# Attention with a softmax offset on one NeuronCore: scores from f32r parts on 64-row tiles, with a new order of banks and steps

## The chip, the cores and the metric

The program runs on one core of a Trainium2 chip. The metric is the device time of one execution in microseconds (us): 1390.99 us for the kernel before (median of 3 runs, 1390.61 to 1391.22). A core has TensorE (PE in the profile; PEld is its weight load), VectorE (DVE), ScalarE (ACT), GpSimd (POOL) and SyncE (SP), which issues the DMAs here. They run side by side and meet at semaphores.

## The reference

One layer on 4 sequences of 1024 tokens with 128 channels: attention with 16 heads of 8 channels and a distance bias, then a mixture of 64 experts; each is followed by a residual and a layer norm. All data is float32.

```
qkv    = x @ W_qkv.T + b_qkv                       # B=4, S=1024, H=16, Hd=8
scores = einsum('bhqd,bhkd->bhqk', q, k) / sqrt(8)
bias   = -slopes[h] * |pos_k - pos_q|              # slopes fall by 2**-0.5 a head
probs  = softmax(scores + bias)
x      = layernorm(x + (probs @ v) @ W_out.T + b_out)
shared = silu(x @ Ws_up) @ Ws_down                 # 64 hidden
w      = top-8 of x @ centroids.T + expert_biases, by sigmoid, normalised
routed = sum over the 64 experts of w[e] * silu(x @ W_up[e]) @ W_down[e]
x      = layernorm(x + shared + routed)
```

## The kernel before

**Stages.** (1) Projection of q, k and v from a transposed x. (2) Attention. (3) Layer norm and the choice of experts. (4) Experts, in two halves of 2048 tokens. The change is in stages 1 and 2.

**Scores as one matmul.** Attention goes by groups: a group is 4 heads of one sequence, 16 groups in all. q and k are each split into 3 bfloat16 parts whose sum is the float32 value. The parts are written to DRAM (`parts_to_dram`, L366 and L371) and read back several times over into two stacks, `q_stack` and `k_stack` (`load_stack`, L391 and L396): 72 partitions hold the 9 products of parts, 48 hold the distance bias, 3 hold the negated row maximum. One bfloat16 matmul over up to 128 partitions then gives a block of exact scores. There are 3 buffers of stacks.

**Two passes.** Pass A finds the row maximum. A tile is 128 queries by 1024 keys of one head: two matmuls of 512 columns (L535) into a slot of `ring_a`, which has two slots of two banks. VectorE adds the correction near the diagonal and takes the maximum in one custom instruction over 1024 columns (L1001); a 0.08 us instruction behind it writes the result. A group has 32 tiles. The maxima are split into parts, transposed by TensorE, copied, and sent by DMA into the last rows of `q_stack` (L409). Pass B computes the scores transposed, 128 keys by 512 queries, with the maximum already subtracted (L648), into one of the two banks of `ring_b`. ScalarE applies the exponential (L863) into `probs`. GpSimd multiplies the diagonal blocks (L1297). TensorE multiplies by v with a column of ones for the sum (L605), in full float32, the four heads in four column groups of 32 of the array, accumulated in `ring_u`. After 8 key blocks ScalarE copies the accumulator (L854), TensorE transposes it (L587), VectorE divides.

**Order.** It is written out by hand. A step is one key block of pass B for 4 heads; a group has 16 steps, so there are 256. TensorE's program for a step is: scores of heads 0 and 1, probs times v of the step two before, scores of heads 2 and 3, then two tiles of pass A of the next group (4 matmuls). Transposes of maxima and of outputs take a turn in `ring_a`. Each score matmul waits until the exponential of two score matmuls before has emptied its bank:

```
                        n = s * HG + h
                        if not (first and n < 2):
                            pe.wait_ge(exp_done, i * STEPS * HG + n - 1)
```

Pass A of the whole first group, 32 tiles, runs ahead of step 0, with the rest of the projections between its tiles. The last 16 steps have no tile beside them; the output projection takes their place (L544, L550).

**Start.** SP's queue loads x, the constants and the stacks' constant rows; then, for the first sequence, it writes the parts to DRAM, waits for them (L386) and reads the stacks. For the later sequences, ScalarE and GpSimd make the parts in three buffers of `part_sb` while pass A of group 0 runs, and SP writes them out in turn.

Of the kernel before, what the change touches and what calls it, by code (L numbers as in the profile page):

```python
# [28 lines left out]
T = B * S  # L29
# [4 lines left out]
NPART = 3  # L34
ROWS_QK = NPART * NPART * HD
ROWS_BIAS = 2 * NQT * NPART
ROW_MAX = ROWS_QK + ROWS_BIAS
BETA = 48.0
STEPS = 2 * NQT
LAG = 2  # L40
NP_SLOTS = 4
TILES = NQT * HG
PARTS_OUT = (16 * 2 * NPART, 16 * NPART)
LOADS = 5
# [4 lines left out]
def host_constants():  # L49

    bf16 = mybir.dt.np(mybir.dt.bfloat16)

    def parts(v):
        out, rest = [], v.astype(np.float32)
        for _ in range(NPART):
            p = rest.astype(bf16)
            out.append(p)
            rest = rest - p.astype(np.float32)
        return out
# [3 lines left out]
    k_rows = np.zeros((H // HG, 128 - ROWS_QK, HG, S), bf16)  # L63
    q_rows = np.zeros((128 - ROWS_QK, HG, S), bf16)
    for j in range(NQT):
        side = np.sign(j - pos // 128).astype(np.float32)
        here = (pos // 128 == j).astype(np.float32)
        for c in range(NPART):
            q_rows[NPART * j + c] = here
            q_rows[NPART * (NQT + j) + c] = here * (pos - 128 * j)  # L70
        for h in range(H):
            s = slopes[h]
            line = np.where(side == 0, -BETA * s, side * s * (pos - 128 * j).astype(np.float32)).astype(np.float32)
            for c, (a, b) in enumerate(zip(parts(line), parts(-side * s))):
                k_rows[h // HG, NPART * j + c, h % HG] = a
                k_rows[h // HG, NPART * (NQT + j) + c, h % HG] = b
    k_rows[:, ROWS_BIAS:ROWS_BIAS + NPART] = 1.0
# [3 lines left out]
    for e in range(E):  # L81
# [3 lines left out]
        "k_rows": k_rows.reshape(H // HG, 128 - ROWS_QK, HG * S),  # L85
        "q_rows": q_rows.reshape(128 - ROWS_QK, HG, 2, S // 2).transpose(0, 2, 1, 3).reshape(-1, HG * S),
        "corr_add": corr.astype(np.float32),
# [3 lines left out]
        "ident16": np.eye(128).astype(bf16),  # L91
# [4 lines left out]
def build(nc, a, out):  # L96
# [4 lines left out]
    with ctx:  # L101
# [10 lines left out]
        q_parts = nc.dram_tensor("q_parts", [NPART, NG, HD, HG * S], bf16)  # L112
        k_parts = nc.dram_tensor("k_parts", [NG, NPART, HD, HG * S], bf16)
# [3 lines left out]
        x1 = sb("x1", [128, NT, D])  # L117
        ident32 = sb("ident32_sb", [128, 128])
        ident16 = sb("ident16_sb", [128, 128], bf16)
# [15 lines left out]
        q_stack = sb1("q_stack", [128, 3, HG * S], bf16)  # L135
        k_stack = sb1("k_stack", [128, 3, HG * S], bf16)
# [7 lines left out]
        row_max = sb1("row_max", [128, 2, 16])  # L144
        max_rest = sb1("max_rest", [128, 16])
        max_parts = sb1("max_parts", [128, 2, NPART, 16], bf16)
        max_rows = sb1("max_rows", [NPART * 16, 2, 128], bf16)
        rden = sb1("rden", [128, 2, 4, HG, 1])
        w_qkv = sb1("w_qkv", [128, 3 * D])
        b_q = sb1("b_q", [128, 2])  # L150
        b_qs = sb1("b_qs", [128, 2])
        b_v = sb1("b_v", [128, D])
        part_sb = sb1("part_sb", [128, 3, NPART, S], bf16)

# [3 lines left out]
        rest = flat[:, T + 2 * S:T + 4 * S].rearrange("p (a b) -> p a b", a=2)  # L158
# [41 lines left out]
        ring_b = ps("ring_b", [128, 2, 512])  # L200
        ring_u = ps("ring_u", [128, 2, 512])


        ld_first = sem("ld_first")
        ld_const = sem("ld_const")
# [6 lines left out]
        rest_d = sem("rest_d")  # L212
        rest_p = sem("rest_p")
        mid = sem("mid")
# [5 lines left out]
        stacked = sem("stacked")  # L220
        corr_ld = [sem(f"corr_ld{h}") for h in range(HG)]
        a_full = sem("a_full")
        a_free = sem("a_free")
        dve_chain = sem("dve_chain")
        max_split = sem("max_split")
        max_in = sem("max_in")
        st_full = sem("st_full")
        exp_done = sem("exp_done")
# [53 lines left out]
        LD_CONST = 12 * 16  # L282
# [5 lines left out]
        def ring_step(s, first, last):  # L288

            e = []  # L290
            if s == 2:
                e.append(("max", 1))
            if s == 3 and not first:
                e.append(("u", 1))
            if s == 10 and not last:
                e.append(("max", 0))
            if s == 11:
                e.append(("u", 0))
            if not last:
                e += [("tile", 2 * s), ("tile", 2 * s + 1)]  # L300
            elif 4 <= s < 11:

                e += [("at", c) for c in [s - 4] if c < 6] + [("pr", c) for c in [s - 5] if c >= 0]
            elif s == 12:
                e.append(("at", 6))
            elif s == 13:
                e.append(("pr", 6))
            return e

        def ring_list(first, last):  # L310
            return [x for s in range(STEPS) for x in ring_step(s, first, last)]

        FULL = len(ring_list(False, False))
        START = TILES + 1
        MAX_AT = 20

        def ring_base(i, first):

            return START if first else START - 1 + i * FULL

        def base_slot(first):
            return (START if first else START - 1) % 2

# [1076 lines left out]
```

## Time and profile before

| | |
|---|---|
| median of 3 runs | 1390.99 us |
| profiled execution, span from first to last instruction | 1389.4 us |
| TensorE busy (matmuls) | 1270.6 us, 91% |
| TensorE weight loads | 579.9 us, 42% |
| VectorE busy | 1082.1 us, 78% |
| ScalarE busy | 939.0 us, 68% |
| GpSimd busy | 384.9 us, 28% |
| DMA | 57.95 MB, mean 42 GB/s |
| granted TensorE clock, mean | 0.969 of 2.4 GHz |

The profile gives no device time of the profiled execution itself beyond its span, which is 1.6 us under the median of the runs. Matmuls are pipelined: the profile's duration of one (0.38 us for 512 columns) holds its way through the array, and the next begins before it ends. So TensorE's busy share says little; what counts is the distance from one matmul's start to the next.

### The profile page before, as it was taken

How to read it: one execution, taken by the hardware profiler on the slowest of the kernel's cores; microseconds unless marked ns; L12 is line 12 of the kernel's file. 1: busy time of each engine (PE TensorE's matmuls, PEld its weight loads, DVE VectorE, ACT ScalarE, POOL GpSimd, SP SyncE). 2: the span in 40 equal slices, each digit the busy share in tenths (PEclk: the TensorE clock that was granted, in tenths of full speed). 3: DMA queues.
4: the chain of work that ended last, by engine and by line, in shares of the span. 5: the costliest groups of instructions: out<-in, count | busy, mean ns of one | idle time of the engine just before them, and what ended most of it. 6: DMA issues, size and time to landing. Idle time of an engine off the chain costs nothing. (4 is left out here: it accounts for less than half of the span.)

```text
span 1389.4 us, 22512 instructions
## 1 busy us (share of the span) xinstructions
PE 1270.6 (91%) x6440; PEld 579.9 (42%) x6440; DVE 1082.1 (78%) x2127; ACT 939.0 (68%) x1710; POOL 384.9 (28%) x471
## 2 busy tenths in 40 slices
PE   2379999999999999999999999669999998999995
PEld 1132223222222322232232234347777775677774
DVE  1288888888888888888888885577887878878777
ACT  2157777777777777777777777756666677666665
POOL 2164321231132123113212311343333332333330
PEclk7699999999999999999999999969999999999998
DMA  8244101110110110111011000001001000100111
GB/s 198 83 140 129 42 19 54 52 27 36 52 40 21 55 52 25 39 53 37 24 55 50 12 2 1 14 1 29 24 24 28 24 24 15 28 24 24 28 38 47
DMA packets 48970, 57.95 MB, mean 42 GB/s; under 512 B 14810, under 2 KB 43354, under 8 KB 45402
## 3 DMA queue, kind: packets, MB, share of 16 engines
q1 hardware_dynamic: 48898, 57.04, 13.6%
q8 instruction: 39, 0.64, 0.2%
q14 instruction: 33, 0.27, 0.1%
HBM read 48.24 MB, written 8.39 MB: 41 GB/s over the span
## 5 line engine op out<-in xcount | busy, mean ns | idle before, releaser
L1001 DVE CUSTOM_DVE_ANT_0 junk<-ring_a,corr_add_sb 128x1024 bf16<-128x1024 f32 x512 | 610.0, 1221 | 146.5 <-PE ring_a L535 146.5
L863 ACT ACTIVATE probs<-ring_b 128x512 f32<-128x512 f32 x1024 | 555.8, 595 | 214.3 <-PE ring_b L648 214.0
L535 PE MATMUL ring_a<-k_stack,q_stack 120*128 120x512 bf16 x1024 | 275.3, 382 | 62.8 <-DMA q_stack<-q_parts 42.1
L1297 POOL TENSOR_TENSOR probs<-probs,corr_mul_sb 128x512 f32<-128x512 f32 x128 | 163.7, 1279 | 593.2 <-ACT probs L863 593.2
L648 PE MATMUL ring_b<-q_stack,k_stack 128*128 128x512 bf16 x1024 | 319.0, 385 | 3.6 <-ACT probs L863 2.5
L605 PE MATMUL ring_u<-probs,v_stage 128*32 128x512 f32 x2048 | 272.7, 605 | 1.3 <-POOL probs L1297 1.3
L936 ACT ACTIVATE hid<-ring_b 128x512 f32<-128x512 f32 x264 | 158.0, 598 | 131.9 <-PE ring_b L743 131.9
L1191 DVE TENSOR_TENSOR hid_w<-ring_u,hid 128x512 f32<-128x512 f32 x256 | 177.1, 692 | 88.4 <-ACT hid L936 84.4
L648 PEld LDWEIGHTS ring_b<-q_stack,k_stack 128*128 128x128 bf16 x1024 | 80.3, 97 | 323.5 <-ACT probs L863 284.1
L1196 DVE TENSOR_TENSOR hid_lo<-hid_w,hid_hi 128x512 fp32r<-128x512 f32 x264 | 182.1, 690 | 0.1
L535 PEld LDWEIGHTS ring_a<-k_stack,q_stack 120*128 120x128 bf16 x1024 | 91.5, 97 | 191.4 <-DVE row_max L1001 46.8
L942 ACT CAST hid_hi<-hid_w 128x512 fp32r<-128x512 f32 x264 | 161.6, 612 | 4.3 <-DVE hid_w L1191 4.0
L768 PE MATMUL ring_a<-hid_hi,w_hi 128*128 128x512 f32 x256 | 147.5, 576 | 0.0
L1331 POOL CAST w_hi<-w_raw 128x128 fp32r<-128x128 f32 x128 | 53.7, 419 | 274.7 <-DMA w_sel<-in_select 153.6
L743 PE MATMUL ring_b<-x_hi,w_hi 128*128 128x512 f32 x256 | 104.2, 407 | 5.6 <-DVE hid_w L1191 4.9
L743 PE MATMUL ring_b<-x_lo,w_hi 128*128 128x512 f32 x256 | 102.1, 399 | 0.0
L743 PE MATMUL ring_b<-x_hi,w_lo 128*128 128x512 f32 x256 | 102.0, 398 | 0.0
L768 PE MATMUL ring_a<-hid_lo,w_hi 128*128 128x512 f32 x256 | 101.4, 396 | 0.0
L746 PE MATMUL ring_u<-cw_t,w_sel 128*128 128x512 f16 x256 | 100.8, 394 | 0.0
L768 PE MATMUL ring_a<-hid_hi,w_lo 128*128 128x512 f32 x256 | 100.5, 392 | 0.0
L1333 POOL TENSOR_TENSOR w_lo<-w_raw,w_hi 128x128 fp32r<-128x128 f32 x128 | 92.5, 723 | 10.3
L605 PEld LDWEIGHTS ring_u<-probs,v_stage 128*32 128x32 f32 x2048 | 40.3, 108 | 75.8 <-issue 73.6
(122 smaller groups left out, 887.2 us busy)
## 6 DMA issues: line engine op xcount, KB each, us to landing
k_stack<-k_parts SPq DMA_DIRECT2D x16, 576.0 KB
q_stack<-q_parts SPq DMA_DIRECT2D x48, 192.0 KB
w_raw<-in_w_pairs SPq DMA_DIRECT2D x64, 128.0 KB, 2.0
k_stack<-in_k_rows SPq DMA_DIRECT2D x16, 448.0 KB
corr_add_sb<-in_corr_add SPq DMA_DIRECT2D x64, 64.0 KB, 1.8
q_parts<-part_sb SPq DMA_DIRECT2D x24, 128.0 KB, 3.9
k_parts<-part_sb SPq DMA_DIRECT2D x12, 256.0 KB
probs<-in_x_t SPq DMA_DIRECT2D x4, 512.0 KB, 6.0
```

The source lines that it names most:

```text
L535: return nc.tensor.matmul(ring_a[:, slot, 512 * half:512 * half + 512], q_stack[0:ROW_MAX, ds(buf, 1), q_at(qt // 4, h, 128 * (qt % 4)):q_ ...
L605: last = nc.tensor.matmul(ring_u[32 * h:32 * h + 32, qh, :], v_stage[:, kt, h, :], probs[:, s % NP_SLOTS, h, :], start=kt == 0, stop=kt == ...
L648: nc.tensor.matmul(ring_b[:, h % 2, :], k_stack[:, ds(buf, 1), h * S + 128 * kt:h * S + 128 * kt + 128].rearrange("p a s -> p (a s)"), q_s ...
L743: last = nc.tensor.matmul(ring_b[:, q % 2, :], w, x[:, tok:tok + 512], start=m == 0, stop=m == 2)
L768: last = nc.tensor.matmul(acc[:, q, :], w, h[:, q, :], start=start and m == 0, stop=stop and m == 2)
L863: nc.scalar.activation(probs[:, s % NP_SLOTS, h, :], ring_b[:, h % 2, :], ACT.Exp).then_inc(exp_done, 1)
L936: nc.scalar.activation(hid[:, q % 2, :], ring_b[:, q % 2, :], ACT.Silu).then_inc(h_act, 1)
L942: nc.scalar.copy(hid_hi[:, q, :], hid_w[:, q % 2, :]).then_inc(hi_done, 1)
L1001: nc.vector.tensor_tensor_reduce(out=junk[:, slot, :], in0=ring_a[:, slot, :], in1=corr_add[:, h, 896 - 128 * qt:896 - 128 * qt + S], scal ...
L1191: nc.vector.tensor_tensor(hid_w[:, q % 2, :], ring_u[:, q % 2, :], hid[:, q % 2, :], ALU.mult).then_inc(hw_done, 1)
L1196: nc.vector.tensor_tensor(hid_lo[:, q, :], hid_w[:, q % 2, :], hid_hi[:, q, :].bitcast(f32), ALU.subtract).then_inc(lo_done, 1)
L1297: nc.gpsimd.tensor_tensor(blk, blk, corr_mul[:, ds((i % 4) * HG, HG), :], ALU.mult).then_inc(diag_done, 1)
```

## The change

The change rebuilds stages 1 and 2, and leaves 3 and 4 as they are.

- **Parts.** q and k are split into 2 parts of type f32r (float32 with 12 mantissa bits rounded off; the experts' stage has such operands already), with 3 products of parts. The stacks hold 32 bias rows, 24 product rows and 2 rows for the maximum: 58 partitions. The heads with even number lie in partitions 0 to 63, the odd ones in 64 to 127. A score or pass A matmul uses 56 or 58 rows from partition 0 or 64.
- **Where parts come from.** ScalarE writes the high part from PSUM in one instruction, and for the later sequences the float32 value in a second. VectorE (first sequence) or GpSimd subtracts. The scale of q is folded into the weights. The parts lie in the tile `x1` in 2 buffers, not 3, so the residual x is loaded behind the last part. The bias rows are first copied from the inputs to DRAM tensors of the program (`q_bias`, `k_bias`), and SP waits for this copy before anything else.
- **Banks.** `ring_a` has pass A tiles (and at the end the output projection) alone. The other four banks are `ring_c`: three turn among scores, transposed maxima and transposed outputs, the fourth is the one accumulator of probs times v.
- **Order.** Pass A runs 24 tiles ahead of pass B throughout, over the groups' bounds: 24 tiles before step 0, 2 tiles in each of the steps 0 to 243, none in the last 12. In a step, halves of a tile and score matmuls alternate, and always from different halves of the partitions. All steps are written out; there are no hardware loops in attention.
- **Helpers.** The splitting of maxima moves from VectorE to GpSimd, the copies of transposed maxima and outputs from VectorE to ScalarE. VectorE's reciprocal and product read SBUF.

```
-        q_stack = sb1("q_stack", [128, 3, HG * S], bf16)
-        k_stack = sb1("k_stack", [128, 3, HG * S], bf16)
+        q_stack = sb1("q_stack", [128, 3, 2, S], f32r)
+        k_stack = sb1("k_stack", [128, 3, 2, S], f32r)
...
-        ring_b = ps("ring_b", [128, 2, 512])
-        ring_u = ps("ring_u", [128, 2, 512])
+        ring_c = ps("ring_c", [128, 4, 512])
+        ring_b = ring_c[:, 0:2, :]
+        ring_u = ring_c[:, 2:4, :]
+        accum_u = ring_c[:, 3, :]
...
+            sp.wait_ge(bias_copied, 32)
+            load_q_bias(0)
+            load_bias(0)
...
+            for buf in range(1, 3):
+                load_q_bias(buf)
+            for g in range(1, 3):
+                load_bias(g)
+                load_products(g)
             for j in range(2, 2 * B):
                 if j == 2 * B - 2:
-                    sp.wait_ge(a_free, MAX_AT + 1)
-                    max_rows_in(0, 0)
...
+                    max_rows_in(0)
...
+            def tile_half(t, half):
+                g, k = divmod(t, GROUP_TILES)
                 qt, h = tile_of(k)
+                r, at = 64 * (h % 2), 512 * (h // 2)
                 return nc.tensor.matmul(
+                    ring_a[:, t % 2, 512 * half:512 * half + 512],
+                    q_stack[r:r + ROWS_A, g % 3, qt // 4, at + 128 * (qt % 4):at + 128 * (qt % 4) + 128],
+                    k_stack[r:r + ROWS_A, g % 3, h // 2, 512 * half:512 * half + 512],
                     start=True, stop=True)
...
+            def b_bank(entry):
+                if entry >= 3:
+                    pe.wait_ge(b_free, entry - 2)
+                return ring_c[:, entry % 3, :]
...
+            for p in range(N_STEP):
+                t0 = 2 * p + LEAD
+                tiles = t0 < TILES
+                if p % NQT == 5 and p // NQT + 1 < HALVES:
+                    transpose_max(p // NQT + 1)
...
+                if tiles:
+                    tile_first(t0)
+                scores(p, ORDER[0])
+                if tiles:
+                    tile_second(t0)
+                scores(p, ORDER[1])
+                if p >= LAG:
+                    p_t_v(p - LAG)
+                if p % NQT == 2 and p >= NQT:
+                    transpose_u(p // NQT - 1)
+                if tiles:
+                    tile_first(t0 + 1)
+                scores(p, ORDER[2])
+                if tiles:
+                    tile_second(t0 + 1)
+                scores(p, ORDER[3])
...
                 if j >= 2:
+                    act.wait_ge(parts_out[isk], PARTS_OUT[isk] * (j // 2))
...
+                nc.scalar.activation(part_sb[:, j % 2, 0, :].bitcast(f32r), psum, ACT.Identity,
+                                     bias=b_qs[:, isk:isk + 1], scale=1.0).then_inc(qk_taken, 1)
```

TensorE's program over one regular step, before (`ring_b` takes scores, `ring_a` pass A tiles, `ring_u` probs times v):

```order
L605 MATMUL ring_u<-probs,v_stage 32x512 x4
L648 MATMUL ring_b<-q_stack,k_stack 128x512 x2
L535 MATMUL ring_a<-k_stack,q_stack 128x512 x4
L648 MATMUL ring_b<-q_stack,k_stack 128x512 x2
L605 MATMUL ring_u<-probs,v_stage 32x512 x4
```

The same place in the changed program, from one probs times v to the next (`ring_c` takes scores and the accumulator):

```order
L632 MATMUL ring_c<-probs,v_stage 32x512 x4
L540 MATMUL ring_a<-k_stack,q_stack 128x512
L597 MATMUL ring_c<-q_stack,k_stack 128x512
L540 MATMUL ring_a<-k_stack,q_stack 128x512
L597 MATMUL ring_c<-q_stack,k_stack 128x512
L540 MATMUL ring_a<-k_stack,q_stack 128x512
L597 MATMUL ring_c<-q_stack,k_stack 128x512
L540 MATMUL ring_a<-k_stack,q_stack 128x512
L597 MATMUL ring_c<-q_stack,k_stack 128x512
L632 MATMUL ring_c<-probs,v_stage 32x512 x4
```

The counts are the same, 8 matmuls of 512 columns between two probs times v. They stood in runs of 2, 4 and 2; now the two kinds alternate one by one, and one tile of pass A stands on either side of probs times v.

SP's queue at the start, before, from the loads of group 1's stacks to the first maxima (`in_k_rows` are bias rows, `part_sb` holds parts):

```order
L377 DMA k_stack<-in_k_rows 56x4096
L391 DMA k_stack<-k_parts 72x1x4096
L396 DMA q_stack<-q_parts 24x1x4096 x3
L371 DMA q_parts<-part_sb 32x4x512 x6
L366 DMA k_parts<-part_sb 4x32x1024 x3
L371 DMA q_parts<-part_sb 32x4x512 x6
L366 DMA k_parts<-part_sb 4x32x1024 x3
L409 DMA q_stack<-max_rows 3x16x128
```

In the changed program, from the bias rows of group 2 to the first maxima (here `x` is the tile that holds the parts):

```order
L375 DMA k_stack<-k_bias 32x2048 x2
L383 DMA k_stack<-k_parts 8x2048 x3
L388 DMA q_stack<-q_parts 16x1x2048
L388 DMA q_stack<-q_parts 8x2048
L383 DMA k_stack<-k_parts 8x2048 x3
L388 DMA q_stack<-q_parts 16x1x2048
L388 DMA q_stack<-q_parts 8x2048
L401 DMA q_parts<-x 64x2x512 x4
L397 DMA k_parts<-x 128x1024 x2
L401 DMA q_parts<-x 64x2x512 x4
L397 DMA k_parts<-x 128x1024 x2
L416 DMA q_stack<-max_rows 2x8x128 x2
```

A load of one group's stacks is 12 transfers where it was 5, and two groups are loaded, not one, before the parts of the second sequence are written.

## Rows read from the trace of the kernel before

**Rows 1.** Stages: span, busy time by engine (instructions), clock, DMA share, GB/s.

```profile
0.00:38.20 38.20, 8.10 (x24) 4.36 (x24) 4.79 (x4) 8.85 (x11) 7.73 (x7) 0.75 0.76 187
38.20:56.80 18.60, 0.02 (x1) 0.03 (x2) 0.00 (x0) 0.00 (x0) 0.00 (x0) 0.50 0.21 77
56.80:101.80 45.00, 36.77 (x139) 16.39 (x139) 39.75 (x68) 21.86 (x25) 26.29 (x14) 0.92 0.41 129
101.80:833.60 731.80, 717.21 (x3971) 215.85 (x3970) 614.05 (x1167) 534.89 (x989) 174.13 (x156) 1.00 0.13 42
833.60:881.10 47.50, 44.84 (x288) 18.44 (x291) 22.40 (x84) 34.93 (x66) 10.63 (x9) 1.00 0.01 1
881.10:1389.40 508.30, 463.67 (x2024) 324.83 (x2016) 401.14 (x806) 338.45 (x622) 166.15 (x285) 0.96 0.09 25
```

**Rows 2.** Timeline, one regular step: start, duration, engine, line, operation [idle before].

```profile
315.25 1.06 PE L605 MATMUL ring_u<-probs,v_stage 128*32 128x512 f32 x8
...
316.25 0.61 PE L648 MATMUL ring_b<-q_stack,k_stack 128*128 128x512 bf16 x2
...
316.67 1.08 ACT L863 ACTIVATE probs<-ring_b 128x512 f32<-128x512 f32 x2 [0.50 <-PE ring_b L648]
316.69 1.03 PE L535 MATMUL ring_a<-k_stack,q_stack 120*128 120x512 bf16 x4
...
317.81 0.10 PEld L648 LDWEIGHTS ring_b<-q_stack,k_stack 128*128 128x128 bf16 x1 [0.37 <-ACT probs L863]
...
318.13 0.16 PEld L605 LDWEIGHTS ring_u<-probs,v_stage 128*32 128x32 f32 x8 [0.23 <-issue]
```

**Rows 3.** Timeline, a step of the last group, with no tile of pass A.

```profile
837.67 0.61 PE L648 MATMUL ring_b<-q_stack,k_stack 128*128 128x512 bf16 x2
838.10 2.16 ACT L863 ACTIVATE probs<-ring_b 128x512 f32<-128x512 f32 x4 [0.72 <-PE ring_b L648]
...
839.24 0.10 PEld L648 LDWEIGHTS ring_b<-q_stack,k_stack 128*128 128x128 bf16 x1 [0.39 <-ACT probs L863]
...
839.56 1.07 PE L605 MATMUL ring_u<-probs,v_stage 128*32 128x512 f32 x8
...
840.55 0.11 PEld L648 LDWEIGHTS ring_b<-q_stack,k_stack 128*128 128x128 bf16 x2 [0.84 <-ACT probs L863]
```

**Rows 4.** Lines from 101.8 to 833.6 us: busy, mean ns, idle before.

```profile
L1001 DVE CUSTOM_DVE_ANT_0 junk<-ring_a,corr_add_sb 128x1024 bf16<-128x1024 f32 x480 | 572.5, 1221 | 103.2 <-PE ring_a L535 103.2
```

**Rows 5.** Timeline of the pass A stage, VectorE: two tiles in a row.

```profile
91.99 1.22 DVE L1001 CUSTOM_DVE_ANT_0 junk<-ring_a,corr_add_sb 128x1024 bf16<-128x1024 f32 x1
...
93.14 1.22 DVE L1001 CUSTOM_DVE_ANT_0 junk<-ring_a,corr_add_sb 128x1024 bf16<-128x1024 f32 x1
```

**Rows 6.** Timeline of the experts' stage: f32r matmuls and a weight load.

```profile
1102.58 0.39 PE L743 MATMUL ring_b<-x_hi,w_hi 128*128 128x512 f32 x1
1102.81 0.40 PE L743 MATMUL ring_b<-x_lo,w_hi 128*128 128x512 f32 x1
...
1102.58 0.19 PEld L743 LDWEIGHTS ring_b<-x_lo,w_hi 128*128 128x128 f32 x1
```

**Rows 7.** Timeline of the last group: copy and transposes of an accumulator.

```profile
841.96 0.59 ACT L854 COPY u_sb<-ring_u 128x512 f32<-128x512 f32 x1
...
843.88 0.60 PE L587 MATMUL ring_a<-ident_sb,u_sb 128*128 128x128 f32 x4
```

**Rows 8.** Timeline of the start: last write of first parts, stack load, first score.

```profile
28.03 0.72 SPq L366 DMA_DIRECT2D k_parts<-part_sb  x1
...
38.29 0.90 SPq L391 DMA_DIRECT2D k_stack<-k_parts  x1
...
56.78 1.89 PE L535 MATMUL ring_a<-k_stack,q_stack 120*128 120x512 bf16 x4 [42.09 <-DMA q_stack<-q_parts]
```

**Rows 9.** Timeline of the pass A stage: a projection, and ScalarE's wait for a part buffer.

```profile
64.31 1.88 PE L510 MATMUL ring_b<-probs,w_qkv 128*128 128x512 f32 x4
...
86.14 1.11 ACT L819 ACTIVATE probs<-ring_b,b_qs 128x1024 f32<-128x1024 f32 x1 [2.47 <-DMA k_parts<-part_sb]
```

**Rows 10.** Timeline of the last group: two steps with output projection beside them.

```profile
854.80 1.07 PE L605 MATMUL ring_u<-probs,v_stage 128*32 128x512 f32 x8
...
858.10 1.06 PE L605 MATMUL ring_u<-probs,v_stage 128*32 128x512 f32 x8
```

More of the change, by code:

```diff
@@ L285, in build, with b_step @@
         DOWN_LAG = 3
-        def ring_step(s, first, last):
+        def b_step(p):
             e = []
[L291 to L304, printed above, removed]
+            if p % NQT == 5 and p // NQT + 1 < HALVES:
+                e.append(("max", p // NQT + 1))
+            e += [("unit", STEPS * (p // STEPS) * HG + p % STEPS * HG + h) for h in ORDER[:2]]
+            if p % NQT == 2 and p >= NQT:
+                e.append(("u", p // NQT - 1))
+            return e + [("unit", STEPS * (p // STEPS) * HG + p % STEPS * HG + h) for h in ORDER[2:]]
@@ L305, in ring_step @@
                 e.append(("at", 6))
-            elif s == 13:
+            if p == N_STEP - 2:
                 e.append(("pr", 6))
             return e
[L310 to L322, printed above, removed]
@@ new lines, in p_t_v @@
+            def p_t_v(p):
+                i, s = divmod(p, STEPS)
+                qh, kt = divmod(s, NQT)
+                if kt == 0 and p >= NQT:
+                    pe.wait_ge(u_taken, p // NQT)
+                if s in (0, 4):
+                    pe.wait_ge(v_staged, 2 * i + s // 4 + 1)
+                if diag_index(s) is not None:
+                    pe.wait_ge(diag_done, 8 * i + diag_index(s) + 1)
+                else:
+                    pe.wait_ge(b_free, last_unit(p) + 1)
+                for h in range(HG):
+                    last = nc.tensor.matmul(accum_u[32 * h:32 * h + 32, :], v_stage[:, kt, h, :],
+                                            probs[:, s % NP_SLOTS, h, :], start=kt == 0, stop=kt == NQT - 1)
+                last.then_inc(pv_done, 1)
@@ L677, in _ @@
+            for p in range(N_STEP - LAG, N_STEP):
+                p_t_v(p)
+            transpose_u(HALVES - 1)
+            pe.wait_ge(b_free, len(b_list))
             for c in range(N_CHUNK + 4):
@@ new lines, in _ @@
+            dve.wait_ge(zeroed, 1)
+            for t in range(LEAD):
+                pass_a_tile(t)
+            for p in range(N_STEP):
+                t0 = 2 * p + LEAD
+                n = p // NQT - 1
+                if t0 < TILES:
+                    pass_a_tile(t0)
+                if p % NQT == 3 and n >= 0:
+                    u_recip(n)
+                if t0 < TILES:
+                    pass_a_tile(t0 + 1)
+                if p % NQT == 3 and n >= 0:
+                    u_scale(n)
+                for kind, c in a_step(p):
+                    at_or_pr(kind, c)
```

769 lines of the change are left out of this document (347 added, 422 removed).

## The prediction

> **What bounds the kernel now.** I read the stages first [rows 1]: attention's steps take 731.8 + 47.5 of 1389.4 us, the start and the first pass A tiles 101.8 us, and 508.3 us come behind and are untouched. So the question is the length of a step. In the 240 steps with tiles no engine is full by itself: ScalarE works 534.9 of 731.8 us, VectorE's tiles take 572.5 us and it waited 103.2 us for TensorE [rows 1, 4]. TensorE reads 98% busy, but its durations overlap, so I turned to one step in the timeline [rows 2]. Probs times v starts at 315.25 and again at 318.13: 2.88 us. Of that 0.99 is probs times v itself (to the next score at 316.25), and 8 matmuls follow. These fill TensorE to within 0.05 us. But near 317.81 the last score's weight load waits for an exponential. The last group settles which of the two it is [rows 3]: no tile runs there, four matmuls fewer per step, and the step is still 2.88 us. It is a loop through two banks: score of head 2 at 837.67, its exponential at 838.10 (0.43), two exponentials with starts 0.49 apart and a duration of 0.60 (1.09), the release to 839.24 (0.05), last score and the array's change to probs times v at 839.56 (0.32), probs times v until 840.55 (0.99). Sum 2.88 us. So before the change two limits lie together: this loop, and TensorE's order of work. Both must give way for anything to be won.
>
> Over 16 steps transposes and copies come on top: 731.8/240 = 3.05 us, 0.17 more than 2.88.
>
> **The new step, engine by engine.** Score matmuls stay at 8 per step, but in f32r and from 64 partitions. The trace has f32r only on 128 rows: starts 0.23 us apart (1102.58, 1102.81), against 0.22 for bfloat16 [rows 2, 6]. It has nothing on row halves; the nearest is probs times v, four heads in four column groups: its 8 entries fit in 1.06 us [rows 2]. The two entries of one head share the 0.99 us, some 0.45 each; eight of them in turn would be 3.6 us. So small tiles do run together when their groups differ. The bounds for eight matmuls are: in pairs, 4 x 0.23 = 0.92; one after another, 8 x 0.23 = 1.84, with 1.73 before. I take the pairs, as every neighbour in the new order lies in the other half. The Trainium skill (TensorE: Matmul & The Clock Gate, Part 3 on packing small matmuls) says that tiles in different row groups run at once; no run here shows it, and by it the step would be the forecast's.
> - TensorE: 0.92 + 0.09 (what 0.32 has over one matmul's 0.23) + 0.99 = 2.00 us.
> - VectorE: two tiles at 93.14 - 91.99 = 1.15 us [rows 5]: 2.30 us.
> - ScalarE: four exponentials at 0.49 [rows 3]: 1.97 us.
> - Bank loop, now three banks: score n waits for exponential n - 3. The last score ahead of probs times v waits for head 0 of the step before. So the loop is one exponential (0.60), release 0.05, score and change 0.34, probs times v 0.99, the f32r score of head 0 until its exponential 0.44: 2.42 us. What went is one exponential's 0.49.
>
> The loop sets 2.42; VectorE is next with 2.30. Its refill is tight: a slot is filled 0.66 us after release (0.23 + 0.40 + start 0.03) and must be so within 1.0; the second tile's block starts 1.55 us behind the first's (0.23 + 0.32 + 0.99), 0.40 after its turn. This costs between 0 and 0.1.
>
> Once in 8 steps there come: ScalarE's copy of the accumulator, 0.59, with the next accumulation waiting for it as there is one accumulator now; five ScalarE instructions and a last one of 0.60 fill some 2.75 us against 2.42, so 0.35. Four transposes (0.60 [rows 7], of which 0.44 is array time) with a change of layout: 0.55. The transposed maxima with their copy: 0.25. Together 1.15/8 = 0.14, near the old 0.17. VectorE's reciprocal and product fit into its 8 x 0.12 us. GpSimd takes on the split of maxima, in steps without a diagonal block or ahead of one; it worked 174 of 732 us [rows 1]. So a step is 2.56 us; bounds 2.42 (all hidden) and 2.70 (extras double). 244 steps: 625 us (590 to 659).
>
> The Trainium skill has a rule against this (the same page, section LDWEIGHTS): a weight load's time goes by its columns, so one of 32 rows lasts as long as one of 128. By the trace too 120 and 128 rows load alike, though no run here shows 64. It would leave the f32r load at its 0.19 us [rows 6], which is rival B below.
>
> **The last 12 steps.** Without tiles, with output projection: six at about 3.2 (now 858.10 - 854.80 = 3.30 [rows 10], bound by TensorE) and six at 2.5: 34 us.
>
> **The start.** Parts of the first sequence are in DRAM at 38.2 us [rows 8]. Now two casts fewer and a third part less, but 2.4 MB of bias rows are copied ahead of them, and the sum ahead of the first product load is some 8.1 MB; at 187 GB/s [rows 1] 43 us, with larger packets perhaps 30: I take 35. The product load is 786 KB, not 1152: at the 77 GB/s of the 18.6 us [rows 1] 10 us. So tiles start at 45, not 56.8.
>
> The DMA page of the Trainium skill (DMA: Bandwidth & Descriptors, section on why a DMA increments by 16) says that an outer dimension of 3 keeps a transfer on 3 engines; the share of 0.21 fits 3 of 16. By it the new loads run on 8 or 2 engines, the busiest of them with half the rows of before, and the load is an estimated 9 us, the same.
>
> Then 24 tiles and 12 projections: before, 32 tiles took 45.0 us, 8 over 32 x 1.15. 24 x 1.15 + 8 = 36 gives 81. But part buffers are two now, and ScalarE's wait for one cost up to 2.47 us already with three [rows 9]. The parts of the second sequence stand in SP's queue behind 35 transfers, at 0.4 to 0.9 us issue each some 20 us. TensorE, in order, stops at the projection behind them; I add 10 us. The first maxima, the residual and the next corrections queue on SP behind it, 5 more. Step 0 starts at 96 (bounds 81 and 115), against 101.8 but with 8 tiles fewer done.
>
> **Sum.** 96 + 625 + 34 + 508.3 = 1263.3 us of span; the runs' median lies 1.6 above the span of before, so 1265 us. The terms' own bounds, not all at once, give 1228 to 1300.
>
> **Rivals.**
> - B, weight loads serialise: 8 x 0.19 = 1.52, + 0.09 + 0.99 = 2.60 and 0.15 of extras, 2.75 us. 244 x 2.75 = 671, last steps 36: 1313 us. For it: in f32r a load takes 0.19, twice the 0.10 of bfloat16 [rows 2, 6]. Against: 8 loads of probs times v run together in 0.16 us [rows 2].
> - C, the other side: row halves do not run together in f32r. 8 x 0.23 + 0.09 + 0.99 = 2.92, with extras and the layout's changes 3.12 us (0.15 and 0.05 more); 244 x 3.12 = 761, so 761 + 37 + 96 + 510 = 1404 us, slower by 0.9%. It decides from a step of (1391 - 96 - 37 - 510)/244 = 3.07 us on. For it: no row half is in this trace, and two of them write two banks over all 128 partitions at once, where the column groups write 32 each. A weight load not hidden would make it far worse. Against: nothing but the likeness to probs times v.
> - D, the start: SP's order costs 25 us more than I put, by the corrections and maxima of group 1 behind 4 MB of parts and residual. 1290 us. For it: part writes already made ScalarE wait [rows 9]. Against: the 24 tiles ahead are time in which the queue drains.
> - E, the banks do nothing: probs times v waits for something else (GpSimd's diagonal, the one accumulator) and the step stays at 3.05: 244 x 3.05 = 744, so 1384 with the same rest, 0.5% under before, and no gain if step 0 comes late too.
>
> **How the numbers follow.** Forecast 0.60, B 0.15, C 0.13, D 0.08, E 0.04. The range takes the forecast's own 1228 and, above, B with 25 us of D: 1340. Outside lie C, E and a little at both ends, 0.2. No change means within 0.2%, 2.8 us, about what a measurement tells. Faster: forecast, B, D and half of E, 0.85. Slower: C but for 0.01, and 0.01 of E, 0.13. Same: the 0.02 left.
>
> **What would show it.** In the timeline of a regular step two score matmuls of different halves start within 0.05 us of each other, pairs 0.23 apart; probs times v comes each 2.42 us. TensorE's weight load for the score ahead of probs times v waits for an exponential; VectorE waits little. If starts are 0.19 apart, B; 0.23 and never together, C. Step 0's first exponential near 96 us; if ScalarE waits long for part writes and VectorE for corrections, D. I am wrong if a step is over 2.75 us, whatever the total.

## The result and the profile after

The changed kernel takes 1339.59 us (median of 4 runs, 1338.20 to 1342.59) against 1391.11 us in the same session: ratio 0.9633, 95% interval 0.9619 to 0.9646. That is 51.5 us less, where the prediction had 126. The profiled execution, of 1338.20 us, has a span of 1336.4 us and a mean clock of 0.956. The time lies 0.4 us inside the upper end of the range given (1228 to 1340).

The stages first, as [rows 1] shows them for before. The columns are the same: span, busy time by engine with instructions, clock, DMA share, GB/s. The bounds are VectorE's first tile of pass A, the first exponential, the end of step 243, and the last exponential.

```profile
0.00:49.40 49.40, 10.75 (x27) 5.62 (x28) 13.06 (x5) 5.29 (x8) 7.73 (x7) 0.69 0.82 232
49.40:110.10 60.70, 41.81 (x123) 19.86 (x123) 29.12 (x47) 15.81 (x19) 15.35 (x10) 0.72 0.38 129
110.10:786.80 676.70, 665.64 (x4038) 247.74 (x4036) 602.12 (x1036) 533.96 (x1066) 193.16 (x221) 0.99 0.14 37
786.80:827.80 41.00, 40.18 (x240) 18.95 (x240) 20.92 (x76) 27.25 (x53) 5.64 (x7) 1.00 0.01 2
827.80:1336.40 508.60, 463.57 (x2016) 325.97 (x2016) 401.12 (x806) 338.14 (x621) 165.81 (x285) 0.96 0.09 25
```

Against the prediction's terms: step 0 at 110.1 us instead of 96 (+14.1), 244 steps in 676.7 instead of 625 (+51.7), the last twelve in 41.0 instead of 34 (+7.0), the rest 508.6 (+0.3). So 52 of the missing 73 us of span lie in the length of the step: 676.7/244 = 2.77 us, not 2.56, transposes and copies included.

A regular step in the timeline, which answers to [rows 2]: start, duration, engine, line, operation, idle time before.

```profile
421.65 1.06 PE L632 MATMUL ring_c<-probs,v_stage 128*32 128x512 f32 x8
...
422.65 0.49 PE L540 MATMUL ring_a<-k_stack,q_stack 56*128 56x512 f32 x1
422.65 0.18 PEld L597 LDWEIGHTS ring_c<-q_stack,k_stack 58*128 58x128 f32 x1
422.65 0.49 PE L597 MATMUL ring_c<-q_stack,k_stack 58*128 58x512 f32 x1
...
422.98 0.39 PE L540 MATMUL ring_a<-k_stack,q_stack 56*128 56x512 f32 x1
422.99 0.39 PE L597 MATMUL ring_c<-q_stack,k_stack 58*128 58x512 f32 x1
...
423.19 1.57 ACT L869 ACTIVATE probs<-ring_c 128x512 f32<-128x512 f32 x3 [0.55 <-PE ring_c L597]
...
423.83 0.18 PEld L597 LDWEIGHTS ring_c<-q_stack,k_stack 58*128 58x128 f32 x1 [0.31 <-ACT probs L869]
423.84 0.50 PE L597 MATMUL ring_c<-q_stack,k_stack 58*128 58x512 f32 x1
424.27 0.16 PEld L632 LDWEIGHTS ring_c<-probs,v_stage 128*32 128x32 f32 x8 [0.25 <-issue]
```

Probs times v starts at 421.65 and again at 424.27: 2.61 us, against 2.88 before and 2.42 forecast. A tile half and a score matmul start together (both 422.65, and both near 422.98), so the row halves do run at the same time. The next pair comes 0.33 us later, not 0.23. The first pair's weight loads start only with the pair itself (a fresh load), and such a matmul has a duration of 0.49 to 0.50 instead of 0.39. The last score's weight load waits for the exponential, as forecast. Follow the loop: probs times v until the next score 1.00, that score until its exponential at 423.19 0.54, the exponential 0.60, release 0.05 (the load at 423.83), that score until probs times v 0.43. Sum 2.61 us with the unrounded numbers.

The step without a tile answers to [rows 3]. It is in the last group, and it is as long: 816.10 to 818.70 is 2.60 us.

```profile
816.10 1.07 PE L632 MATMUL ring_c<-probs,v_stage 128*32 128x512 f32 x8
...
817.09 0.73 PE L597 MATMUL ring_c<-q_stack,k_stack 58*128 58x512 f32 x3
...
817.63 2.06 ACT L869 ACTIVATE probs<-ring_c 128x512 f32<-128x512 f32 x4 [0.52 <-PE ring_c L597]
818.28 0.18 PEld L597 LDWEIGHTS ring_c<-q_stack,k_stack 58*128 58x128 f32 x1 [0.89 <-ACT probs L869]
...
818.70 0.16 PEld L632 LDWEIGHTS ring_c<-probs,v_stage 128*32 128x32 f32 x8 [0.24 <-issue]
```

VectorE's tiles from 110.1 to 786.8 us, in the view by lines, answer to [rows 4]: it waits 71.8 us for TensorE instead of 103.2, so VectorE does not bound the step.

```profile
L1020 DVE CUSTOM_DVE_ANT_0 junk<-ring_a,corr_add_sb 128x1024 bf16<-128x1024 f32 x489 | 580.4, 1221 | 74.6 <-PE ring_a L540 71.8 <-issue 0.4
```

The start, which answers to [rows 8, 9], in the timeline and then in windows:

```profile
30.24 1.00 SPq L383 DMA_DIRECT2D k_stack<-k_parts  x3
...
48.04 1.19 PE L540 MATMUL ring_a<-k_stack,q_stack 56*128 56x512 f32 x2 [28.01 <-DMA q_stack<-q_bias]
...
55.19 2.35 POOL L1244 TENSOR_TENSOR x<-probs,x 128x1024 fp32r<-128x1024 f32 x1 [46.86 <-ACT probs L827]
...
57.56 5.51 SPq L401 DMA_DIRECT2D q_parts<-x  x4
...
78.40 1.11 ACT L822 ACTIVATE x<-ring_c,b_qs 128x1024 fp32r<-128x1024 f32 x1 [18.56 <-DMA q_parts<-x]
```

```profile
64.00:70.00 6.00, 0.00 (x0) 0.00 (x0) 1.21 (x2) 0.00 (x0) 0.00 (x0) 0.70 0.56 224
70.00:79.00 9.00, 0.00 (x0) 0.00 (x0) 0.00 (x0) 0.60 (x1) 0.00 (x0) 0.50 0.14 55
...
79.00:96.00 17.00, 14.74 (x50) 7.50 (x50) 7.12 (x11) 9.77 (x12) 8.22 (x4) 0.87 0.33 127
96.00:120.00 24.00, 21.96 (x61) 9.65 (x65) 20.81 (x37) 7.36 (x15) 5.58 (x8) 0.52 0.46 153
```

Tiles start at 48.04. Their loads went out at 30.24, 8 us earlier than before. The writes of the second sequence's q parts leave SP at 57.56, when GpSimd has just made the low part (55.19 + 2.35); the loads ahead of them on SP do not delay their issue. But the slowest of the four lands 17.4 us after it was issued. ScalarE needs their buffer again and waits 18.56 us; TensorE stands in order behind it, with no matmul from 64 to 79 us. The granted clock falls to 0.50 there, 1.2 GHz. It recovers (0.87 from 79 to 96 us, 1.00 from 85 on), and falls a second time behind 96 us, when the projections are done and TensorE has only tiles left, at VectorE's pace. It then stays at 0.50 until 120 us, when step 3 has begun. Before the change it was 0.50 at the same place, but only from 98 to 104 us.

### The profile page after: what moved, and what is told of

It reads as the page before. It is cut to its first block and busy times, and to the rows that moved or that the text cites. A ratio compares the mean times of both kernels' runs of the same rounds, so it can differ in the third digit from the quotient of the medians.

```text
span 1336.4 us, 21804 instructions
## 1 busy us (share of the span) xinstructions
PE 1222.0 (91%) x6440; PEld 618.1 (46%) x6440; DVE 1066.3 (80%) x1968; ACT 920.4 (69%) x1765; POOL 387.7 (29%) x529
## 5 line engine op out<-in xcount | busy, mean ns | idle before, releaser
L869 ACT ACTIVATE probs<-ring_c 128x512 f32<-128x512 f32 x1024 | 537.3, 604 | 153.7 <-PE ring_c L597 152.9
L597 PE MATMUL ring_c<-q_stack,k_stack 58*128 58x512 f32 x1024 | 404.4, 466 | 0.7 <-ACT probs L869 0.7
L540 PE MATMUL ring_a<-k_stack,q_stack 56*128 56x512 f32 x1024 | 349.3, 447 | 36.7 <-DMA q_stack<-q_bias 28.0
L540 PEld LDWEIGHTS ring_a<-k_stack,q_stack 56*128 56x128 f32 x1024 | 159.0, 189 | 293.8 <-DVE row_max L1020 228.3
L632 PE MATMUL ring_c<-probs,v_stage 128*32 128x512 f32 x2048 | 274.3, 608 | 1.3 <-POOL probs L1291 1.3
L952 ACT ACTIVATE hid<-ring_c 128x512 f32<-128x512 f32 x264 | 158.0, 598 | 131.3 <-PE ring_c L750 131.3
L1179 DVE TENSOR_TENSOR hid_w<-ring_c,hid 128x512 f32<-128x512 f32 x256 | 177.1, 692 | 87.8 <-ACT hid L952 83.3
L597 PEld LDWEIGHTS ring_c<-q_stack,k_stack 58*128 58x128 f32 x1024 | 168.6, 185 | 87.1 <-ACT probs L869 83.2
L750 PE MATMUL ring_c<-x_hi,w_hi 128*128 128x512 f32 x256 | 103.4, 404 | 5.8 <-DVE hid_w L1179 5.1
L750 PE MATMUL ring_c<-x_lo,w_hi 128*128 128x512 f32 x256 | 101.8, 398 | 0.0
L750 PE MATMUL ring_c<-x_hi,w_lo 128*128 128x512 f32 x256 | 101.8, 398 | 0.0
```

Source lines behind the costliest of these rows:

```text
L540: return nc.tensor.matmul(ring_a[:, t % 2, 512 * half:512 * half + 512], q_stack[r:r + ROWS_A, g % 3, qt // 4, at + 128 * (qt % 4):at + 12 ...
L597: nc.tensor.matmul(psum, k_stack[r:r + ROWS_B, i % 3, h // 2, 128 * kt:128 * kt + 128], q_stack[r:r + ROWS_B, i % 3, qh, 512 * (h // 2):51 ...
L632: last = nc.tensor.matmul(accum_u[32 * h:32 * h + 32, :], v_stage[:, kt, h, :], probs[:, s % NP_SLOTS, h, :], start=kt == 0, stop=kt == NQ ...
L750: last = nc.tensor.matmul(ring_b[:, q % 2, :], w, x[:, tok:tok + 512], start=m == 0, stop=m == 2)
L869: nc.scalar.activation(probs[:, p % NP_SLOTS, h, :], ring_c[:, entry % 3, :], ACT.Exp).then_inc(b_free, 1)
L952: nc.scalar.activation(hid[:, q % 2, :], ring_b[:, q % 2, :], ACT.Silu).then_inc(h_act, 1)
```

## The experiments

All edits are against the changed kernel, except where said. Ratios are to the kernel before, with their 95% interval; a time without a ratio is that of a single run.

**1. Two banks instead of three for scores.** The last part of the change alone undone: does the third bank matter?

```
-                if entry >= 3:
-                    pe.wait_ge(b_free, entry - 2)
-                return ring_c[:, entry % 3, :]
+                if entry >= 2:
+                    pe.wait_ge(b_free, entry - 1)
+                return ring_c[:, entry % 2, :]
```

and the same two banks in ScalarE's three readers of `ring_c`.

> Scores, maxima and outputs turn in two banks, not three; all else as in the changed kernel. Theory A (a regular step is the loop through the banks: exponential 0.60, release 0.05, last score to probs times v 0.42, probs times v 1.00, first score to its exponential 0.54, sum 2.61 us): a second exponential comes into the loop, 0.49, so a step of 3.10 us and 256 x 0.49 = +125 us, about 1465 us. Theory B (TensorE's f32r weight loads one after another, 8 x 0.19 + 1.09 = 2.60, set the step): the banks have slack, the step stays near 2.6 and the time within 20 us of 1340.

1463.32 us, ratio 1.0516 (1.0493 to 1.0539). Its regular step, in the timeline:

```profile
422.54 0.18 PEld L597 LDWEIGHTS ring_c<-q_stack,k_stack 58*128 58x128 f32 x1 [0.30 <-ACT probs L869]
...
422.96 0.16 PEld L632 LDWEIGHTS ring_c<-probs,v_stage 128*32 128x32 f32 x8 [0.24 <-issue]
...
423.95 0.18 PEld L540 LDWEIGHTS ring_a<-k_stack,q_stack 56*128 56x128 f32 x1 [0.84 <-issue]
```

The step is 3.10 us: 0.49 more, the distance between two exponentials in [rows 3]. So the turn of the banks sets the step, and without the third bank the rest of the change makes the kernel slower than before.

**2. Neighbours in the same half.** This costs the pairs their running side by side in part of the step.

```
-ORDER = (1, 3, 0, 2)
+ORDER = (0, 2, 1, 3)
```

> The order of heads is 0, 2, 1, 3, so that a score follows a half tile on the same 64 partitions instead of the other ones. Work and counts are the same. If matmuls on different halves run together (pairs of starts 4 ns apart in the changed kernel's trace), this takes it away: 8 matmuls in turn at 0.23 = 1.86, + 0.19 of exposed loads + 0.09 + 1.00, a step of about 3.15 us against 2.61, +135 us, 1475 us. If weight loads are the bound either way (theory B), the step stays at 2.6 and the time near 1340.

1410.06 us, 1.0122 (1.0087 to 1.0158), a step of 2.84: 70 us over the changed kernel, where 135 were expected. In its timeline:

```profile
421.17 0.49 PE L540 MATMUL ring_a<-k_stack,q_stack 56*128 56x512 f32 x1
421.28 0.19 PEld L597 LDWEIGHTS ring_c<-q_stack,k_stack 58*128 58x128 f32 x1
421.51 0.39 PE L597 MATMUL ring_c<-q_stack,k_stack 58*128 58x512 f32 x1
...
421.94 2.06 ACT L869 ACTIVATE probs<-ring_c 128x512 f32<-128x512 f32 x4 [0.77 <-PE ring_c L597]
...
422.59 0.18 PEld L597 LDWEIGHTS ring_c<-q_stack,k_stack 58*128 58x128 f32 x1 [0.21 <-ACT probs L869]
...
423.01 1.06 PE L632 MATMUL ring_c<-probs,v_stage 128*32 128x512 f32 x8
```

The score now starts 0.34 us behind the tile half of its own 64 partitions, not with it, so the row halves did run together. The expectation added up TensorE's work. But the last score's load still waits for an exponential, so the bank loop is still the bound, and only this one broken pair lies in it. The 0.34 comes in, and score to exponential falls from 0.54 to 0.43, because the score's load now ran ahead of it: 0.23 more, and 2.61 + 0.23 = 2.84 us.

**3. Shorter exponentials** in 8 of 16 steps.

```
-                nc.scalar.activation(probs[:, p % NP_SLOTS, h, :], ring_c[:, entry % 3, :], ACT.Exp).then_inc(b_free, 1)
+                w = 256 if 4 <= p % STEPS < 12 else 512
+                nc.scalar.activation(probs[:, p % NP_SLOTS, h, 0:w], ring_c[:, entry % 3, 0:w], ACT.Exp).then_inc(b_free, 1)
```

> In 8 of 16 steps of a group (5 to 12) ScalarE computes 256 of the 512 columns of an exponential; the rest of probs keeps older values. Theory A: the loop loses what the exponential loses, 0.60 - 0.38 = 0.22 us, in these steps alone: 2.61 becomes 2.39, or a little more, since VectorE's two tiles need 2.30. 128 steps x 0.2 = -25 us. Theory B: these steps stay at 2.61.

1316.26 us, 23 less. One exponential lasts 0.38 instead of 0.60 there, and the steps 5 to 8 of a group take 9.71 us together instead of 10.40, 0.17 less each on average; steps with full exponentials keep their length. So the exponential's duration lies in the loop. That the single steps vary from 2.29 to 2.57, and that 0.05 of the 0.22 is missing, was not followed up.

**4. Half the tile matmuls.** If weight loads or TensorE's work filled the step, this would shorten it.

```
-                tile_half(t, 0)
+                tile_half(t, 0).then_inc(a_full, 1)
...
-                tile_half(t, 1).then_inc(a_full, 1)
+                pass
```

> The second matmul of every pass A tile is left out (VectorE reads old scores there), so TensorE has 6 matmuls in a step, not 8. Theory A: the loop does not contain it, a regular step stays at 2.61 us, the time within 15 us of 1340 (the refill of tiles is faster in the steps with transposes). Theory B: two f32r loads fewer in a step, 2.60 - 0.38 = 2.22, held by VectorE at 2.30: -75 us.

1341.32 us, a step of 2.64. In the timeline:

```profile
422.75 0.18 PEld L597 LDWEIGHTS ring_c<-q_stack,k_stack 58*128 58x128 f32 x1 [0.62 <-ACT probs L869]
```

Two matmuls and two loads fewer, and the last score's load waits 0.62 instead of 0.31 for the same exponential. With the step without any tile above, this refutes rival B: its 2.60 us meets the measured step by chance, and its mechanism is not what sets it.

**5. The weight load's type.** The operands of scores and tiles are read as bfloat16, weights and moving data alike; rows, order and counts stay.

```
-                    q_stack[r:r + ROWS_A, g % 3, qt // 4, at + 128 * (qt % 4):at + 128 * (qt % 4) + 128],
+                    q_stack[r:r + ROWS_A, g % 3, qt // 4, at + 128 * (qt % 4):at + 128 * (qt % 4) + 128].bitcast(bf16).rearrange("p (n t) -> p n t", t=2)[:, :, 1],
```

and so for the other three operands.

> Score and tile matmuls read the upper halves of the same stacks as bfloat16 (every second 2-byte element), so weight loads are of bfloat16 and the scores are rough. Theory A': of the step's 2.61 us the f32r weight load is in the loop twice where bfloat16's is 0.09 shorter, so the step is 2.61 - 0.18 = 2.43 us, -40 us. If the stride of 4 bytes makes the loads as long as f32r's (0.19), nothing changes and this stays open.

1297.77 us, a step of 2.42: the forecast's step, and the expected 2.43.

```profile
422.61 0.40 PE L597 MATMUL ring_c<-q_stack,k_stack 58*128 58x512 bf16 x1
...
423.05 2.06 ACT L869 ACTIVATE probs<-ring_c 128x512 f32<-128x512 f32 x4 [0.35 <-PE ring_c L597]
...
423.70 0.09 PEld L597 LDWEIGHTS ring_c<-q_stack,k_stack 58*128 58x128 bf16 x1 [0.31 <-ACT probs L869]
...
424.03 0.16 PEld L632 LDWEIGHTS ring_c<-probs,v_stage 128*32 128x32 f32 x8 [0.24 <-issue]
```

Compare with the step of the changed kernel: the load 0.09 instead of 0.18, score to exponential 0.44 instead of 0.54, last score to probs times v 0.33 instead of 0.43. The matmul's own duration is nearly the same (0.38 to 0.40 us in this run; 0.39 before it where the load ran ahead). The loop has two places at which a matmul and its own weight load start together, and each is worth 0.10 us.

**6. The start: more, smaller stack loads**, to tell whether transfers over few DMA engines are what holds it up.

```
-                    for m, c in ((0, 0), (2, 0)):
+                    for m, (kc, qc) in enumerate(PRODUCTS):
...
```

> Where q parts of two products go into the stack in one transfer of 16 rows, two transfers of 8 rows do it. In the changed kernel DMA moved only 45 to 49 GB/s from 70 to 80 us while ScalarE waited 18.6 us for the write of the second sequence's q parts; theory C: two engines drain the 16-row transfers, and what is queued behind them waits. Then the wait shrinks by some 8 us, and tiles start 3 us earlier, -8 to -12 us in all. If the backlog is of bytes alone (rival), nothing changes, within 3 us.

1339.45 us, 0.9634 (0.9605 to 0.9664). VectorE's first tile comes 3.4 us earlier, at 46.0, but from the seventh tile to the eighth it is 23.6 us instead of 20.7, ScalarE's wait grows to 21.35 us where it should have shrunk by 8, and step 0 begins at 109.2 instead of 110.1. The theory falls, and the first tile's time is not what step 0 waits for.

**7. The start: parts ahead of the stack of group 2** on SP's queue.

```
-            for buf in range(1, 3):
-                load_q_bias(buf)
-            for g in range(1, 3):
-                load_bias(g)
-                load_products(g)
+            load_q_bias(1)
+            load_bias(1)
+            load_products(1)
...
                 parts_to_dram(j)
+            load_q_bias(2)
+            load_bias(2)
+            load_products(2)
```

> SP loads group 2's stack behind the last part write, not ahead of the second sequence's parts. The same transfers in another order. Theory C and the byte rival alike: 1.05 MB less stand ahead of these parts and 7 us less on the two busiest engines, so the wait of 18.6 us falls to about 8 and the time by 8 to 14 us. If it does not move, the stall is somewhere else (two part buffers, GpSimd's 2.35 us).

1340.58 us, 0.9649 (0.9622 to 0.9676): nothing won. Yet ScalarE's wait for the part buffer is 5.08 us instead of 18.56, though the writes left only 0.6 us earlier, and the first exponential is at 96.7 us, 13.4 earlier. So it was the transfers of group 2 under way ahead of the writes that held up their landing. It is given back in one step of 17.87 us, the fifth. SP's queue there, in the timeline:

```profile
96.74 2.21 SPq L369 DMA_DIRECT2D q_stack<-q_bias  x2
...
104.78 14.66 SPq L452 DMA_DIRECT2D x<-in_x  x8
119.48 1.34 SPq L406 DMA_DIRECT2D corr_add_sb<-in_corr_add  x2
```

Tile 32 needs the corrections of group 1. They now stand behind the stack of group 2 and the residual, whose issue alone takes 14.66 us.

**8. Both edits of the start.**

> Both edits of the queue. Together they should take most of the 18.6 us wait: step 0 near 92 us and not 110, -15 to -20 us against the changed kernel, about 1322 us.

1342.84 us, 0.9661 (0.9638 to 0.9684). Step 0 at 98.1 where 92 was expected, and one step of 14.03 us: again what is won before step 0 is lost behind it.

**9. The start, with the corrections early and the residual last.** As 7, and between the parts and the stack of group 2 what group 1 needs (the later loop on SP starts one group on, at `range(1, NG)`); POOL adds the residual at step 24 instead of 8.

```
                 parts_to_dram(j)
+            sp.wait_ge(a_free, 24)
+            load_corr(1, 0)
+            sp.wait_ge(a_free, 32)
+            load_corr(1, 1)
+            max_rows_in(1)
+            load_q_bias(2)
+            load_bias(2)
+            load_products(2)
+            max_rows_in(2)
```

> Only the order on SP's queue and one place on POOL's change against the changed kernel: the stack of group 2 goes out behind the part writes, and the corrections and maxima of group 1 ahead of it; the residual rows come last and POOL adds them at step 24 instead of step 8. Theory S (the gain of the earlier first exponential was lost only because tile 32's corrections were queued behind the stack of group 2 and the residual): first exponential at 96 to 98 us, no step of over 6 us in the first 16, last exponential near 814 instead of 827, time 1326. Rival D (the first steps are short of DMA bandwidth whatever the order, so the same bytes hold up another step): a step of over 10 us turns up again, last exponential 825 to 830, time 1339 to 1341.

1327.66 us, 0.9535 (0.9515 to 0.9554): 11.9 us less than the changed kernel. Step 0 is at 101.2, no step of the first 16 is over 3.99 us, and the last exponential is at 817.7 instead of 827.0. In the timeline, what is left of the stall and where the corrections stand:

```profile
65.36 1.11 ACT L829 ACTIVATE x<-ring_c,b_qs 128x1024 fp32r<-128x1024 f32 x1 [5.63 <-DMA q_parts<-x]
...
101.35 0.99 SPq L406 DMA_DIRECT2D corr_add_sb<-in_corr_add  x1
```

Theory S holds: the same bytes in another order, with the residual's place on POOL, take about 12 us less at the start. Step 0 is still some 4 us later than the 96 to 98 expected; why was not followed up.

**10. Probs times v in two halves.** If the loop runs over one exponential, one score and the whole of probs times v, half of the latter should take it off the bound.

```
+                for half in halves:
+                    cols = slice(256 * half, 256 * half + 256)
+                    for h in range(HG):
+                        last = nc.tensor.matmul(accum_u[32 * h:32 * h + 32, cols], v_stage[:, kt, h, :],
+                                                probs[:, s % NP_SLOTS, h, cols],
+                                                start=kt == 0 and half == 0, stop=kt == NQT - 1 and half == 1)
...
+                apart = p >= LAG and (p - LAG) % NQT != NQT - 1
                 if p >= LAG:
-                    p_t_v(p - LAG)
+                    p_t_v(p - LAG, (0,) if apart else (0, 1))
...
                 scores(p, ORDER[3])
+                if apart:
+                    p_t_v(p - LAG, (1,))
```

The second half of the first block starts no accumulation of its own. The Trainium skill (PSUM — Partial Sum Buffer, The four PSUM rules) says that the first matmul of a group clears the written-marks of its whole bank and 32-partition quadrant, so that a later one onto other columns overwrites there. No trace shows marks; the two halves rely on it.

> The probability matmul of a step is issued as two halves of 256 columns, one behind the second score and one behind the fourth; in the last step of eight it stays whole. Theory A (the step is the turn of a bank: exponential 0.60, release 0.05, a score with its weight load 0.43, the whole probability matmul 1.00, score to exponential 0.54): with half of it the turn is 2.12, ScalarE's four exponentials (4 x 0.60) become the bound, and a split step takes 2.42 to 2.48 instead of 2.61; 7 steps of 8 are split: 244 x 7/8 x 0.16 = 34 us less, 1305 (1298 to 1312). Rival P (TensorE's own work fills the step: four pairs 0.34 + 0.25 + 0.34 + 0.25, the probability matmul 1.0 and the changes of layout): two more changes of layout add 0.09 each, a step of 2.79, 38 us more, 1378. In between, 2.55 to 2.65 and 1335 to 1345, would say that both are about equally long.

1306.37 us, 0.9384 (0.9368 to 0.9400): 33 us less than the changed kernel, 34 expected. A regular step is 2.46 us. In the timeline, one half step:

```profile
424.95 0.64 PE L634 MATMUL ring_c<-probs,v_stage 128*32 128x256 f32 x8
...
425.52 0.50 PE L540 MATMUL ring_a<-k_stack,q_stack 56*128 56x512 f32 x1
...
425.52 0.50 PE L597 MATMUL ring_c<-q_stack,k_stack 58*128 58x512 f32 x1
...
425.85 0.39 PE L540 MATMUL ring_a<-k_stack,q_stack 56*128 56x512 f32 x1
...
426.18 0.16 PEld L634 LDWEIGHTS ring_c<-probs,v_stage 128*32 128x32 f32 x8 [0.37 <-issue]
```

It is 1.23 us: half of probs times v until the next pair 0.57, two pairs 0.33 and 0.33. No weight load of a regular half step waits for an exponential any more. Half of probs times v took some 0.43 us out of the loop (1.00 less 0.57); the step fell by 0.15, because TensorE's own order of work is the bound now, with ScalarE idle for 0.20 us of a step of 2.46.

**11. Both, 9 and 10.**

> Both edits together, meant as the best version. If both theories hold, the sum: 1340 - 14 - 34 = 1292. If only the split helps, 1305; if only the start helps, 1326.

1290.85 us (1287.46 to 1296.73), 0.9272 (0.9256 to 0.9287). The two gains add up, as expected (1292). It is the fastest version here, 100 us under the kernel before and 49 under the changed one.

## Why the prediction went wrong in size

**By its own signs.** Two matmuls of different halves start together (a tile half and a score, not two scores), and the load ahead of probs times v waits for an exponential, as said. Probs times v comes each 2.61 us, not 2.42, and pairs 0.33 us apart where their loads are fresh. "I am wrong if a step is over 2.75 us" holds for the mean step, extras included: 2.77. That 1339.59 us still lies in the range is luck: the 1340 was made from rival B and 25 us of D, and neither came as described.

**Right:** the bound of the step. Three banks, four scores, one exponential, one score and probs times v in a loop: experiments 1, 3 and 5 each change one interval of this loop and move the step by about as much (0.49, 0.17 and 0.19 us), experiment 2 adds 0.23 in it, experiment 10 takes half of one interval out until TensorE's order binds, and experiment 4 takes away work outside it and moves the step by only 0.03. The row halves run together, so rival C falls; and E falls with experiment 1, where a bank less costs its 0.49 us a step. The Trainium skill's rule on packing (TensorE: Matmul & The Clock Gate, Part 3) agrees with the trace: the pair at 422.65 starts 4 ns apart. The rest behind attention is unmoved, and the direction was right.

**Wrong, 46 us: the terms "score and change 0.34" and "f32r score of head 0 until its exponential 0.44".** They measured 0.43 and 0.54; the other three terms were right to 0.01. Both came from bfloat16 rows [rows 3], in which a load lasts 0.10. The f32r load of 0.19 [rows 6] was quoted in the prediction, but weighed only as a rival in which eight loads queue up. It costs in another way. A load that runs ahead, beside an earlier matmul, is hidden. Where the load itself had to wait, for a released bank or for the end of probs times v, part of it shows: score to exponential is 0.54 us behind a fresh f32r load, 0.43 behind one that ran ahead (experiment 2) and 0.44 behind a fresh bfloat16 load (experiment 5). So 0.11 of the 0.18 us shows, not all of it. The loop has exactly two such places, and 2 x 0.095 x 244 = 46 us. The experiment with bfloat16 operands gives back 0.19 per step, and 42 us in a single run (1297.77 against 1339.59). The Trainium skill (the same page, section LDWEIGHTS) has a load's time go by columns alone: an estimated 0.107 us for 128 columns. The row counts agree with it, since 58 rows load no faster than 128 did; for f32r the trace's 0.18 to 0.19 differs, and the measurement decides. The float32 loads of 32 columns ahead of probs times v take 0.11 us each in this trace.

**Wrong, 5 us: extras.** Steps with a copy or a transpose take 3.09, 2.77, 3.42, 2.88 and 2.82 us, and 16 steps 44.3; with two steps at the start (3.98 and 3.55, at the low clock for the most part), 0.16 per step instead of 0.14.

**Wrong, 7 us: the last twelve steps.** "Six at about 3.2" was taken from [rows 10] (3.30). Now four steps with the transposes and the output projection take 3.79 us each and one 4.38, and two more 3.40. In the timeline of the last group:

```profile
796.93 1.07 PE L632 MATMUL ring_c<-probs,v_stage 128*32 128x512 f32 x8
...
797.93 0.73 PE L597 MATMUL ring_c<-q_stack,k_stack 58*128 58x512 f32 x2
...
798.59 0.66 PE L561 MATMUL ring_a<-ident_sb,attn 128*128 128x128 f32 x4
799.08 1.06 PE L567 MATMUL ring_a<-w_out,a_t 128*128 128x128 f32 x8
...
800.07 0.73 PE L597 MATMUL ring_c<-q_stack,k_stack 58*128 58x512 f32 x2
...
800.72 1.07 PE L632 MATMUL ring_c<-probs,v_stage 128*32 128x512 f32 x8
```

TensorE works through without a stop: probs times v 1.00, two scores 0.66, transposes 0.49, projection 0.99, two scores 0.65. Before, the same five took 1.00, 0.45, 0.43, 0.90 and 0.52 (sum 3.30). With bfloat16 operands (experiment 5) the two pairs of scores take 0.55 each and the step 3.58 us. So 0.21 of the 0.49 us is the f32r load again; the other 0.28 stays open.

**Wrong, 14 us: the start,** half of rival D. The queue was named, and the wait of ScalarE for a part buffer; it was priced at 10 us and took 18.56, which is 8.6 of the 14. The other half of D, the corrections of group 1, holds nothing up in the changed kernel and shows only in experiments 7 and 8. The bounds (81 to 115) held 110.1. The low clock was not in the sum: the last ten of the 24 tiles run at 1.2 GHz and follow each other at 1.27 us instead of 1.15, about 1 us in all. The first tile, 3 us later than forecast, hardly mattered: experiment 6 moved it by 3.4 us and step 0 by 0.9. Experiments 7 to 9 show why such a price can't be read off one wait: what is moved forward moves something else back, and only the third order left nothing late.

The remaining 1.6 us is the distance from span to median, 3.2 here and 1.6 before. The profiled execution took 1338.20 us, 1.8 over its span; the other 1.4 is that it was faster than the median.

## What to carry to other kernels

Write the loop that bounds a step as a list of intervals, and take each interval from a row with the operand types it will have. Count part of a weight load wherever its matmul is released late (0.10 to 0.11 us of an f32r load here). When one long instruction group stands in such a loop, try issuing it in two halves at two places: here that gave 33 us with no further bank. On a queue in order, a transfer moved forward is free only if all that it passes is needed later than before.

## What the runs showed of the hardware

- A tile half and a score in different row halves of the array, both f32r, start 4 ns apart and last no longer than alone (0.39 us); behind a fresh load both last 0.49, but in bfloat16 only 0.40 instead of 0.38.
- The f32r load of 128 columns takes 0.18 to 0.19 us for 56, 58 and 128 rows. When it runs ahead it is hidden: neighbours in the same half still start 0.23 us apart in experiment 2.
- Halving the columns of probs times v costs little: from its start to the next pair it is 0.57 us with 8 entries of 256 columns, 1.00 with 512.
- How long SP takes to issue a transfer varies: the same eight residual loads took 5.28 us in the changed kernel and 14.66 us in experiment 7, where a single one took 7.47, while the first stack loads took 0.33 each (three in 1.00).
